# A recurrence's state-minus-input differences, both halves on TensorE, and their absolute values read from PSUM by ScalarE

**Profiler page.** One profiled execution on the slowest core, in us unless ns is written; L12 is line 12 of the kernel. 1 busy time (PEld: TensorE's weight loads), 2 busy tenths in 40 slices (PEclk: granted clock), 3 DMA queues, 4 the chain that ended last, 5 costly groups with the idle time before them and its releaser, 6 DMA issues.

```text
span 952.5 us, 17273 instructions
## 1 busy us (share of the span) xinstructions
PE 882.6 (93%) x5277; PEld 722.1 (76%) x5277; DVE 780.4 (82%) x2047; ACT 557.3 (59%) x1323; POOL 418.8 (44%) x491
## 2 busy tenths in 40 slices
PE   6999999999998879889877999989999999999995
PEld 5888888888886467747765797876768888888883
DVE  5787888889987647737799999968699999999996
ACT  5666666667767544447874323356755565556555
POOL 5776767667765256456416577432710000000002
PEclk9999999999999899999998899999999999999998
DMA  8333323223225023511012211010056666666651
GB/s 313 112 109 101 109 92 121 99 100 116 92 95 184 6 68 86 81 45 34 23 46 90 87 47 45 1 50 18 8 153 183 182 176 175 172 179 175 178 139 44
DMA packets 47280, 98.46 MB, mean 103 GB/s; under 512 B 7137, under 2 KB 23585, under 8 KB 46194
## 3 DMA queue, kind: packets, MB, share of 16 engines
q1 hardware_dynamic: 44754, 92.64, 32.0%
q0 software_dynamic: 2464, 5.05, 3.0%
HBM read 75.25 MB, written 22.41 MB: 103 GB/s over the span
## 4 chain that ended last, share of the span: by engine, by line
PE 68%; DVE 14%; issue 7%; ACT 5%; DMA 3%; POOL 2%; SPq 1%; another core or an unknown queue 0%; DVEq 0%; POOLq 0%; ACTq 0%
PE PS L2064 15%; PE PS L2066 14%; PE PS L2065 14%; PE PS L2135 5%; PE PS L2123 5%; DVE rb L1861 3%; PE PS L2147 3%; PE PS L2361 3%; DVE keep L1842 2%; PE PS L2347 2%; PE PS L2286 1%; DVE dfb L1847 1%; DVE PS L1830 1%; PE PS L2292 1%; DMA WR<-in_w 1%
## 5 line engine op out<-in xcount | busy, mean ns | idle before, releaser
L460 POOL TENSOR_TENSOR rs<-ms,neghalf 128x4 f32<-128x4 f32 (+1 forms) x28 | 26.0, 930 | 273.2 <-DVE nm L454 271.7
L708 POOL TENSOR_TENSOR P<-P,rl 128x256 f32<-128x256 f32 (+1 forms) x128 | 104.4, 836 | 69.8 <-DVE rl L1366 69.8
L1293 ACT ACTIVATE FG<-PS 128x512 f32<-128x512 f32 x112 | 67.2, 600 | 93.1 <-PE PS L2066 93.1
L942 ACT ACTIVATE P<-P,mn 128x128 f32<-128x128 f32 (+1 forms) x256 | 112.6, 444 | 0.4 <-DVE mn L1359 0.4
L2064 PE MATMUL PS<-XTh,W 128*128 128x512 f32 x256 | 100.5, 393 | 1.7 <-DMA W<-w3s 0.8
L2065 PE MATMUL PS<-XTl,W 128*128 128x512 f32 x256 | 99.7, 390 | 0.0
L2066 PE MATMUL PS<-XTh,W 128*128 128x512 f32 x256 | 99.7, 389 | 0.0
L2047 DVE TENSOR_TENSOR FU<-FG,PS 128x512 f32<-128x512 f32 x112 | 77.1, 688 | 17.6 <-ACT FG L1293 3.5
L1359 DVE CUSTOM_DVE_ANT_0 P<-PS,cmask 128x128 f32<-128x128 f32 (+1 forms) x256 | 75.9, 352 | 18.5 <-issue 18.2
L2030 DVE TENSOR_TENSOR FHL<-FH,FHH 128x512 fp32r<-128x512 f32 x128 | 89.8, 702 | 0.9 <-ACT FHH L1279 0.9
L949 ACT ACTIVATE Uh<-PS 128x512 fp32r<-128x512 f32 x64 | 38.3, 598 | 81.6 <-PE PS L2066 81.5
(11 more groups left out here) (472 smaller groups left out, 2560.2 us busy)
## 6 DMA issues: line engine op xcount, KB each, us to landing
GI<-coef SPq DMA_DIRECT2D x56, 256.0 KB, 4.2
GW<-coef SPq DMA_DIRECT2D x56, 256.0 KB, 4.2
w3s<-WS SPq DMA_DIRECT2D x32, 384.0 KB, 2.6
W<-w3s SPq DMA_DIRECT2D x32, 384.0 KB, 3.3
Wb<-decay SPq DMA_DIRECT2D x7, 1024.0 KB, 4.6
WR<-in_w SPq DMA_DIRECT2D x32, 192.0 KB, 2.6
WR<-in_w SPq DMA_DIRECT2D x16, 256.0 KB, 2.9
w12f<-WS SPq DMA_DIRECT2D x16, 256.0 KB, 2.1
```

The source lines that it names most:

```text
L708: last = pool.tensor_tensor(v, v, f, ALU.mult)
L942: last = act.activation(P[:, slot, c:c + w], P[:, slot, c:c + w], ACT.Exp, scale=-1.0, bias=mn[:, par, q:q + 1], accum_out=ls[:, par, q:q ...
L1293: act.activation(FG[:, k % 2, :], bank(4 + k % 2), ACT.Silu).then_inc(sem("fg_done"), 1)
```

**Old kernel.**

| what | value |
|---|---|
| time, median of 3 | 957.0 us |
| profiled execution, its own time | 954.63 us |
| its span | 952.5 us |
| mean granted TensorE clock | 0.977 |
| TensorE matmul busy, whole span | 882.6 us (93%) |
| VectorE busy | 780.4 us (82%) |
| ScalarE busy | 557.3 us (59%) |
| GpSimd busy | 418.8 us (44%) |

**Task.**

```python
def step(carry, inp):
    ln, nm, sg = carry
    a_t, b_t, vl_t, vs_t = inp
    ln = _stable_lse(a_t + ln, b_t)
    dec = a_t[..., None] + nm
    new = b_t[..., None] + vl_t[:, None, :]
    m = jnp.maximum(dec, new)
    ssum = sg * jnp.exp(dec - m) + vs_t[:, None, :] * jnp.exp(new - m)
    nsg = jnp.where(jnp.sign(ssum) == 0, 1, jnp.sign(ssum))
    nm = m + jnp.log(jnp.abs(ssum) + EPS)        # EPS = 1e-8
    y = (nsg * jnp.exp(nm - ln[..., None])).sum(-2)
    return ((ln, nm, nsg), y)
# then y @ W_o.T, a residual and a layer norm
```

**Patch.** Both halves' differences are made by TensorE in PSUM with the matrix -1/2 times the identity, in the order of the state scans' halves, and ScalarE takes Abs with a scale of 2 from PSUM, right behind that half's Sign. VectorE's difference and its semaphore are gone. TensorE refills an input half after ScalarE has read that half, where the first half's refill waited for VectorE before.

```diff
                 for h in range(2):
                     act.wait_ge(sem("scan1_done"), 2 * g + h + 1)
                     act.activation(later(gb[g % 2], h), later(r0b[g % 2], h), ACT.Sign, bias=tiny[:, 0:1]).then_inc(sem("sgn_done"), 1)
+                    act.wait_ge(sem("less_done"), 2 * g + h + 1)
+                    act.activation(half(dfb[g % 2], h), state_input(h), ACT.Abs, scale=2.0).then_inc(sem("abs_done"), 1)
...
-                act.wait_ge(sem("diff_done"), g + 1)
-                act.activation(half(dfb[g % 2], 0), half(dfb[g % 2], 0), ACT.Abs).then_inc(sem("abs_done"), 1)
-                act.wait_ge(sem("less_done"), g + 1)
-                act.activation(half(dfb[g % 2], 1), state_input(1), ACT.Abs, scale=2.0).then_inc(sem("abs_done"), 1)
...
-            def first_diff(g):
-                dve.wait_ge(sem("scan1_done"), 2 * g + 1)
-                dve.scalar_tensor_tensor(half(dfb[g % 2], 0), state_input(0), -2.0, half(r0b[g % 2], 0),
-                                         ALU.mult, ALU.add).then_inc(sem("diff_done"), 1)
...
-                first_diff(g)
                 if g:
                     floor_scan(g - 1, 0)
...
-                dve.wait_ge(sem("less_done"), B)
+                dve.wait_ge(sem("less_done"), 2 * B - 1 + h)
...
             def inputs_out(g, h):
...
-                if g and h:
-                    pe.wait_ge(sem("abs_done"), 2 * g)
-                elif g:
-                    pe.wait_ge(sem("diff_done"), g)
+                if g:
+                    pe.wait_ge(sem("abs_done"), 2 * g - 1 + h)
...
-            def second_diff(g):
-                pe.wait_ge(sem("scan1_done"), 2 * g + 2)
+            def state_diff(g, h):
+                pe.wait_ge(sem("scan1_done"), 2 * g + h + 1)
                 for n in range(2):
-                    last = pe.matmul(state_input(1)[:, n * CH:n * CH + CH], less_half[:, :], half(r0b[g % 2], 1)[:, n * CH:n * CH + CH],
+                    last = pe.matmul(state_input(h)[:, n * CH:n * CH + CH], less_half[:, :], half(r0b[g % 2], h)[:, n * CH:n * CH + CH],
                                      start=False, stop=True, skip_group_check=True)
                 last.then_inc(sem("less_done"), 1)
...
                 if g in (1, 2):
                     busy(6 if g == 1 else 4)
-                second_diff(g)
+                state_diff(g, 0)
+                state_diff(g, 1)
                 if g == B - 1:
-                    pe.wait_ge(sem("diff_done"), B)
+                    pe.wait_ge(sem("abs_done"), 2 * B - 1)
                     for c in range(2):
                         ln_transpose(pe, 3, c)
```

**Estimate beforehand.** The prediction took the pace to pass from VectorE to TensorE: about 2 us over the last four rounds, 1 for the changeover, 1.4 in the last, early rounds cancelling, together about 4 us slower: 960.5 us, range 957 to 964.

**Effect.** The kernel now needs 0.9% more time.

The kernel became slower: 966.76 us (median of 4 runs, 963.35 to 967.01) against 956.73 us (median of 4), a ratio of 1.009 with a 95% interval of 1.0071 to 1.011. The profiled execution has a span of 964.9 us where the one of before has 952.5 us.

The account below looks back on a forecast made before the run.

Parts of the forecast that it names:

- ScalarE has the same number of passes and is not the limit: All rounds: ScalarE was taken not to bind, and no time was charged for it; later stages only shift.
- The early rounds: First rounds: VectorE's gain of about 1.2 us in the second roughly cancels longer TensorE and ScalarE work in the opening one.
- TensorE's takeover: Middle rounds: 12.06 us of TensorE work plus a 1.88 us difference makes 13.9 us, more than VectorE's 13.15 us.
- the forecast's terms: Later rounds: about 2 us over the last four, about 1 us for the fourth round's changeover, 1.4 us in the last.
- The last round: Last round: two transposes also stand ahead on TensorE, where only 0.45 us was idle, leaving 1.4 us more.
- The fall of the clock: TensorE's granted clock, only 0.68 from 514 to 528, might be lifted by the extra matmuls.
- the half-microsecond: Gain of half a microsecond that comes back if the extra matmuls lift TensorE's clock from 514 to 528.

**Why the prediction missed its range.**

The forecast was slower, 960.5 us in a range of 957 to 964; the kernel took 966.76 us against 956.73. The direction was right, the size was not, and the direction came true through a cause that the forecast had put at nothing. The kernel that its sum describes, with ScalarE not in the way, took 956.27 us, level with the kernel before (ratio 0.9996, 0.9981 to 1.001). That the sign agreed was luck.

**Main cause: the order of ScalarE's program.** The change put each half's absolute value directly behind its sign. Twice in the recurrence other ScalarE work comes after them: two exponentials with a table load in round 1, and the rounding of the decay weights in round 2, both for sequences 4 to 7. Before, they ran ahead of both absolute values; now they stand behind both, these wait for TensorE, and VectorE needs the result at once. It idled 6.02 us for the exponentials and 4.27 us for the rounded weights. With only those two pieces put back ahead of the absolute values, and everything else of the change kept, the kernel took 956.27 us, a ratio of 0.9996 to the kernel before where the change has 1.009. With only the exponentials put back it took 960.16 us, a ratio of 1.003. With only the new ScalarE order, and the differences left where they were, the kernel before took 963.23 us instead of 956.83.

**The step that failed:** "ScalarE has the same number of passes and is not the limit". A count of passes and a busy share of 59% say nothing of what stands behind a wait. The diff showed it: the lines of the exponentials and of the rounding did not move, but the two waits that stood below them moved above. ScalarE took its instructions in the order of its program: the exponentials' arguments were there at 517.3 and their table load began at 523.09, right behind the second absolute value. The Trainium skill, page "PSUM — Partial Sum Buffer", section "Engine vs sequencer instructions", calls ScalarE's queue strict first in, first out. The trace agrees, by these 5.8 us.

**The early rounds did not cancel.** The forecast let a saving in round 1 (counted from 0) cancel a loss in the opening one, and gave round 2 nothing. In the kernel after, round 0 lost 2.31 us, round 1 4.99 us and round 2 3.66 us. With the order put back the three do not cancel either, they gain 2.55 us: round 0 loses 0.76 us, rounds 1 and 2 gain 1.13 and 2.18. The traces show where the gain of rounds 1 and 2 comes from, since VectorE's timeline shows no idle time in them before. Round 1 is shorter by the difference that VectorE no longer forms, 1.13 us from its start to that of the scan behind it. Round 2 is shorter by the same, 1.11 us, and by a subtraction for the decay weights of 0.68 instead of 2.35 us, less a new wait of 0.65 us for TensorE.

**TensorE's takeover was right.** The forecast was that one more difference of 1.88 us makes a TensorE round of 13.9 us, more than VectorE's 13.15. It measured 14.16 us. Of that 0.2 us is idle: the second half's refill waits for absolute value, sign and absolute value on ScalarE, 1.02 + 1.03 + 0.92 us. With the order put back, rounds 3 to 6 are 2.97 us longer than before and the last one 0.59 us, together 3.6 us, where the forecast's terms add up to 4.4. In the changed kernel little of it shows. Rounds 5 and 6 are 1.00 and 0.54 us longer, but round 3 is 1.13 us shorter, since TensorE had waited for VectorE before it and VectorE then waited for TensorE only 0.34 us, and round 4 is level (0.13 us). With the first half's differences left out on TensorE but for 128 of 1024 columns, and ScalarE's order put back, the kernel took 949.73 us instead of 956.27. So these seven eighths of TensorE's added work cost 6.5 us, about what taking the differences off VectorE earns. That is why the change, with the order put back, moves the time by nothing that can be measured.

**One term was mis-sized.** The last round was charged 1.4 us; from round 7 to the last sum the kernel took 22.02 us, 0.58 us more. VectorE did wait 3.35 us there, but it no longer had a difference to form, and its floor addition took 1.55 us instead of 3.37. In both kernels that addition ended 1.1 us after GpSimd's pair of products (607.60 and 606.51 us before, 620.04 and 618.96 after), which fits an addition that waits for GpSimd either way, so that most of VectorE's wait ahead of it cost nothing. No run tried this apart.

**One term came true without effect.** The fall of the clock from 514 to 528 (0.68 granted before) is gone with the order put back: 1.00 granted, with TensorE busy for 13.30 us there instead of 9.38. But VectorE was busy for 13.93 of the 14 us in both, and round 1 gained no more than its own difference, so the half-microsecond set against it did not appear. In the changed kernel the fall is not saved but moved: TensorE stood idle for 6.59 us behind VectorE before 531.32, the clock granted from 530 to 535 was 0.50, the 1.2 GHz level, and sixteen products with the output weights took 3.06 us where they take 1.95 at full clock.

**What to carry to other kernels.**

When an edit moves a wait within one engine's program, list everything on that engine that now stands behind it, and ask who needs it next; a loop body with special cases (here rounds 1 and 2) must be read once for each case. A mostly idle engine is no protection: ScalarE was 58% busy, and the two displaced pieces cost 5.7 and 3.3 us (by the ratios 1.009, 1.003 and 0.9996). When work moves from the engine that sets the pace to one that is nearly as full, work out the receiver's new round first: TensorE's 12.06 us of work and 1.88 us more, against VectorE's 13.15, said that the middle rounds could only lose, and with ScalarE's order put back four of them lost 2.97 us.

**What the runs showed that was not expected.**

A small VectorE operation with its operands in SBUF can last until a GpSimd operation that was issued just before it has ended. The subtraction of the rounded decay weights (32x512) took 0.68 us with the order put back, when it was issued 0.54 us ahead of GpSimd's product. It took 2.89 us with only the exponentials put back and 2.90 us in the changed kernel, issued just as the first product of such a pair ended; it ended some 0.5 us after the second. A 128x4 operation took 2.09 us in the same way, against a median of 0.17. Scans, and the statistics over 128x128, kept their lengths beside the same products. The Trainium skill, page "SBUF — State Buffer", section "Who interferes with whom", says that VectorE operations with both inputs in SBUF contend with GpSimd's reads, and that the order of issue decides who is blocked. The trace agrees for the subtraction, 0.68 against 2.89 us. So against the kernel with the order put back, the late rounding costs 2.2 us of longer subtraction on top of the idle ahead of it. The kernel before had met part of this too, as its timeline of VectorE shows:

```profile
532.87 2.35 DVE L1792 TENSOR_TENSOR WUr<-wu,WUr 32x512 fp32r<-32x512 f32 x1
```

There it was issued 0.55 us behind the start of the pair's first product and ended 0.5 us after that product; GpSimd's second product then took 2.80 us instead of 2.34.

Why the opening round lengthened by 2.31 us in the profile after but by 0.76 us with the order put back was not settled by an experiment. The wait for TensorE's refill of the first input half was 4.87 us in the one and 3.31 us in the other. The two kernels have the same instructions up to there, and the filler matmuls ahead of it took until 504.4 us at a lower clock (0.50 granted from 495 to 500) in the one profile and until 501.8 us in the other.
